# Decoder layer on one core: head-loop products for maxima interleaved, next batch's row moves regrouped, TensorE program written out

### Which function is being tuned?

```python
def attn(x, Wq, Wk, Wv, memory, memory_norm, memory_weight):   # x is layernorm(x)
    q, k, v = x @ Wq.T, x @ Wk.T, x @ Wv.T                      # 4 x 8 query heads of 32; 8 heads of keys and values
    scores = jnp.einsum('bsqhd,bthd->bqhst', qh, kh) * scale
    probs = softmax(scores)
    a_dot = jnp.einsum('bqhst,bthd->bsqhd', probs, vh)
    sigma_q = jax.nn.elu(q.reshape(b, s, 4, 256))
    a_mem = sigma_q @ memory / (sigma_q @ memory_norm)
    return a_dot * (1.0 - w) + a_mem * w                        # w = sigmoid(memory_weight)
...
x = x + attn(_layernorm(x), ...)
x = x + long_convolution(_layernorm(x), k, fside_S2_0, ctx_2048, ctx_2048)
x = x + ffn(_layernorm(x), weight, weight_scale, bias)          # activations rounded to float8, then x_q @ w + bias
```

### What does the change do?

In each step of the head loop the order of TensorE's work goes from maximum 0, scores 0, weighted values, maximum 1, scores 1, maxima 2 and 3 to maximum 0, scores 0, maximum 1, weighted values, maximum 2, scores 1, maximum 3. The statistics of the next batch's rows go from group 3 to stages q1 and q2, and their normalising from group 4 to q4 and q5. The four splits into halves and their turning DMAs go from groups 5 to 7 into the four steps of group 6, with a second buffer (`rq`, free by then) in turn with the first, and a semaphore each. GpSimd's preparation of the filter goes to VectorE in stages k0 and k1 of the first batch, and at the start the memory is loaded ahead of the weights. TensorE's programs for attention and for the last product are written out in full; the other engines keep their loops.

```diff
 SUM_AT = 0
-XN_AT = {(5, 2): 0, (6, 0): 1, (6, 2): 2, (7, 0): 3}
+XN_AT = {(6, 0): 0, (6, 1): 1, (6, 2): 2, (6, 3): 3}
+BN_AT = {"q1": (0, 1), "q2": (2, 3)}
+NORM_AT = {"q4": (0, 1), "q5": (2, 3)}
 W_CHUNK = 2 * P
...
-        xT_in = sem("a_xT_in")
+        xT_in = [sem(f"a_xT_in{i}") for i in range(2)]
...
+        k_zero = sem("a_k_zero")
...
         mixed = eq[:, 0, :]
+        halves_of = [xs[:, :, :], rq[:, :, :].bitcast(F16)]
         kf = sq[0:NHC, :, :].rearrange("p a s -> p (a s)")[:, 0:K_W]
...
                     sp.wait_ge((xn_hi_done, xn_lo_done)[part], n * NS + st + 1)
-                    sp.dma_start_transpose(half[:, :, st * P:(st + 1) * P], halves[:, part, :]).then_inc(xT_in, 16)
+                    sp.dma_start_transpose(half[:, :, st * P:(st + 1) * P], halves[:, part, :]).then_inc(xT_in[st % 2], 16)
...
             sp.dma_start(kf[:, P:P + D], k).then_inc(k_in, 16)
-            for n in range(len(CHUNKS)):
-                sp.dma_start(w_raw(n), W_rows[:, :, w_columns(n)]).then_inc(w_in[n], 16)
             for c in range(2):
...
                 sp.dma_start(mem[:, c, DKV:DKV + 1], memory_norm[c * P:(c + 1) * P, :]).then_inc(mem_in, 16)
+            for n in range(len(CHUNKS)):
+                sp.dma_start(w_raw(n), W_rows[:, :, w_columns(n)]).then_inc(w_in[n], 16)
             for st in range(NS):
                 turn(0, first_halves(st), st)
-            for part, half in enumerate((k_hi, k_lo)):
-                sp.wait_ge(k_step, 3 + part)
-                sp.dma_start(k_pad[:, part, :], half).then_inc(k_out, 16)
-            sp.wait_ge(k_out, 32)
...
                 for n in range(5):
+                    if n == 3 and not has_prev:
+                        for part, half in enumerate((k_hi, k_lo)):
+                            sp.wait_ge(k_step, 2 + part)
+                            sp.dma_start(k_pad[:, part, :], half).then_inc(k_out, 16)
+                        sp.wait_ge(k_out, 32)
                     if n == 1:
...
                         sp.wait_ge(pr_filled, (b + 1) * 12)
-                        turn(b + 1, xs, 0)
-                        turn(b + 1, xs, 1)
+                        turn(b + 1, halves_of[0], 0)
                     sp.wait_ge(freed, b * FILLS + AT["rows", g])
...
                     if g == 7 and has_next:
-                        turn(b + 1, xs, 2)
-                        turn(b + 1, xs, 3)
+                        for st in range(1, NS):
+                            turn(b + 1, halves_of[st % 2], st)
                     if not has_next and 2 <= g < 2 + TOE_AHEAD:
...
-            nc.gpsimd.memset(kf[:, 0:P], 0.0)
-            pool.wait_ge(k_in, 16)
-            nc.gpsimd.tensor_scalar(kf[:, P:P + D], kf[:, P:P + D], T_S, None, ALU.mult).then_inc(k_step, 1)
-            pool.wait_ge(k_step, 1)
-            nc.gpsimd.tensor_tensor(kf[:, P + D:K_W], kf[:, P:K_W - D], kf[:, 3 * P:K_W - D + 2 * P], ALU.add).then_inc(k_step, 1)
-            pool.wait_ge(k_step, 2)
-            nc.gpsimd.tensor_scalar(k_hi, kf, 1.0, None, ALU.mult).then_inc(k_step, 1)
-            pool.wait_ge(k_step, 3)
-            nc.gpsimd.tensor_tensor(k_lo, kf, k_hi, ALU.subtract).then_inc(k_step, 1)
-            pool.wait_ge(k_step, 4)
-
...
                     nc.gpsimd.tensor_tensor(sq[:, t % 4, :], eq[:, t % 2, :], rq[:, t % 2, :], ALU.add).then_inc(sq_done, 1)
+                    if t == 2 and has_next:
+                        norm_scale(b + 1)
...
                                                     ALU.add).then_inc(added, 1)
-                    if g == 3 and has_next:
-                        norm_scale(b + 1)
                 add_mixed(NG - 2, b * FILLS + AT["out", NG - 2])
...
                         scores(g, t, 0)
+                        if more:
+                            score_max(g + 2, t, 1)
                         if last[0] >= 0:
...
                         if more:
-                            score_max(g + 2, t, 1)
+                            score_max(g + 2, t, 2)
                         scores(g, t, 1)
...
                             mem_products(3, t)
-                        if more:
-                            score_max(g + 2, t, 2)
                         if more:
...
-            loop_first_last(pe, nb, 1, batch)
+            for b in range(nb):
+                batch(b, b > 0, b + 1 < nb)
...
                 act.wait_ge(norm_done, n * NS + st + 1)
-                if halves is xs:
-                    act.wait_ge(xT_in, 32 * (n * NS + st))
                 nc.scalar.activation(halves[:, 0, :], xin[:, st, :], ACT.Copy, scale=XN_S).then_inc(xn_hi_done, 1)
...
                         if has_next and (g, t) in XN_AT:
-                            xn_hi(b + 1, xs, XN_AT[g, t])
+                            st = XN_AT[g, t]
+                            act.wait_ge(xT_in[st % 2], 16 * (NS * (b + 1) + 2 * (st // 2)))
+                            if st == 1:
+                                act.wait_ge(sq_done, 8 * (b + 1))
+                            xn_hi(b + 1, halves_of[st % 2], st)
                         if t == SUM_AT and g > 0:
...
                                                 1.0 / (XN_S * W_S), mixw[:, 4:5], ALU.mult, ALU.mult).then_inc(pr_freed, 1)
+                    if has_next:
+                        for st in BN_AT.get(stage, ()):
+                            bn(b + 1, st)
+                        for st in NORM_AT.get(stage, ()):
+                            normalise(b + 1, st)
+                    if stage == "k0" and not has_prev:
+                        dve.wait_ge(k_zero, 1)
+                        dve.wait_ge(k_in, 16)
+                        nc.vector.tensor_tensor(kf[:, P + D:K_W], kf[:, P:K_W - D], kf[:, 3 * P:K_W - D + 2 * P], ALU.add).then_inc(k_step, 1)
+                        dve.wait_ge(k_step, 1)
+                        nc.vector.tensor_scalar(k_hi, kf, T_S, None, ALU.mult).then_inc(k_step, 1)
+                    if stage == "k1" and not has_prev:
+                        dve.wait_ge(k_step, 2)
+                        nc.vector.scalar_tensor_tensor(out=k_lo, in0=kf, scalar=T_S, in1=k_hi, op0=ALU.mult, op1=ALU.subtract).then_inc(k_step, 1)
                     if stage == "k0" and has_prev:
...
                             mem_mix(3, t)
-                        if has_next and g == 3:
-                            bn(b + 1, t)
-                        if has_next and g == 4:
-                            normalise(b + 1, t)
                         if has_next and (g, t) in XN_AT:
-                            xn_lo(b + 1, xs, XN_AT[g, t])
+                            st = XN_AT[g, t]
+                            xn_lo(b + 1, halves_of[st % 2], st)
                         if t == SUM_AT and g > 0:
...
-            quad_loop(pe, nt, tile)
+            for n in range(nt):
+                tile(n, n // 4, n % 4)
```

More of the change, by code:

```diff
@@ L326, in _ @@
             pool.wait_ge(ready, 3)
+            nc.gpsimd.memset(kf[:, 0:P], 0.0).then_inc(k_zero, 1)
             def norm_scale(n):
@@ L407, in batch @@
                 scored = {}
-                pe.wait_ge(xT_in, 32 * NS * (b + 1))
+                for i in range(2):
+                    pe.wait_ge(xT_in[i], 16 * NS * (b + 1))
                 def score_max(g, chunk, c):
```

### Where does the old version spend its time?

The page is one execution under the profiler, slowest core; times in us unless marked ns, Lnnn a source line. Parts: engine busy times, 40 slices in busy tenths (PEclk is TensorE's granted clock), DMA queues, the critical chain, the costliest instruction groups (busy, mean ns, idle before and its releaser), DMA issues. The chain is left out here.

```text
span 6901.9 us, 102676 instructions
## 1 busy us (share of the span) xinstructions
PE 6608.0 (96%) x34052; PEld 2972.8 (43%) x34052; DVE 5296.5 (77%) x6953; ACT 2864.0 (41%) x3697; POOL 3554.7 (52%) x1887
## 2 busy tenths in 40 slices
PE   7999999999999999999979999999999999999899
PEld 3433444334443344334434444444444444444344
DVE  6667655676566765667669999999999999999787
ACT  3344333443334433344344444444444444444211
POOL 3455344544345443454456676666676666666100
PEclk9999999999999999999989999999999999999999
DMA  4221122212222122211222222222222222222577
GB/s 115 72 61 34 52 73 70 61 26 63 73 69 62 25 64 73 68 47 39 65 71 83 82 78 80 72 82 83 82 78 79 74 82 83 83 78 75 138 185 174
DMA packets 416882, 527.23 MB, mean 76 GB/s; under 512 B 232240, under 2 KB 333104, under 8 KB 416368
## 3 DMA queue, kind: packets, MB, share of 16 engines
q1 hardware_dynamic: 416368, 520.36, 26.2%
HBM read 305.30 MB, written 147.29 MB: 66 GB/s over the span
## 5 line engine op out<-in xcount | busy, mean ns | idle before, releaser
L377 POOL TENSOR_TENSOR a_base<-a_base,a_probs 128x1024 f32<-128x1024 f32 x512 | 1233.4, 2439 | 735.0 <-ACT a_probs L624 735.0
L1017 POOL TENSOR_TENSOR c_z<-c_z 128x1024 f32<-128x1024 f32 (+1 forms) x512 | 1094.5, 2138 | 846.8 <-DVE c_z L1292 826.6
L701 DVE TENSOR_REDUCE a_max<-a_ps 128x1 f32<-128x512 f32 x2048 | 1322.6, 684 | 187.5 <-PE a_ps L418 185.4
L1080 PE MATMUL c_y<-c_u_hi,c_toe 128*128 128x512 f16 x3584 | 1359.5, 379 | 8.0 <-DVE c_z L1292 4.7
L1081 PE MATMUL c_y<-c_u_lo,c_toe 128*128 128x512 f16 x3584 | 1359.2, 379 | 0.0
L1082 PE MATMUL c_y<-c_u_hi,c_toe 128*128 128x512 f16 x3584 | 1359.1, 379 | 0.0
L624 ACT ACTIVATE a_probs<-a_score 128x1024 f32<-128x1024 f32 x768 | 783.1, 1024 | 466.0 <-PE a_score L500 427.5
L418 PE MATMUL a_ps<-a_ks,a_qs 96*128 96x512 f16 x2048 | 727.8, 387 | 105.4 <-DVE a_max L701 102.1
L1292 DVE TENSOR_TENSOR c_z<-c_y,c_cT 128x512 f32<-128x512 f32 x1024 | 678.5, 682 | 177.3 <-PE c_y L1082 173.0
L1171 ACT ACTIVATE c_u_hi<-c_u 128x1024 f16<-128x1024 f32 x512 | 539.9, 1054 | 593.0 <-DVE c_u L1266 583.5
L1284 DVE TENSOR_TENSOR c_u_lo<-c_u,c_u_hi 128x1024 f16<-128x1024 f32 x512 | 763.9, 1501 | 3.0 <-ACT c_u_hi L1171 3.0
(11 more groups left out here) (151 smaller groups left out, 10487.3 us busy)
## 6 DMA issues: line engine op xcount, KB each, us to landing
c_toe<-toeplitz_halves SPq DMA_DIRECT2D x64, 704.0 KB, 5.4
a_xin<-in_x SPq DMA_DIRECT2D x64, 512.0 KB, 5.3
a_xres<-in_x SPq DMA_DIRECT2D x16, 2048.0 KB, 8.5
a_qs<-a_qk_hi SPq DMA_DIRECT2D x512, 64.0 KB, 2.0
x_rows<-a_xres SPq DMA_DIRECT2D x16, 2048.0 KB, 8.1
c_xr<-x_rows SPq DMA_DIRECT2D x64, 512.0 KB, 6.9
c_cT<-in_ctx_T SPq DMA_DIRECT2D x64, 512.0 KB, 3.7
c_cr<-in_ctx SPq DMA_DIRECT2D x64, 512.0 KB, 5.2
```

What stands on the lines that cost most here:

```text
L377: nc.gpsimd.tensor_tensor(base[:, g % 2, heads, :], base[:, g % 2, heads, :], block_of(g, t)[:, heads, :], ALU.add).then_inc(added, 1)
L701: nc.vector.reduce_max(maxima[:, g % 2, chunk, c:c + 1], bank[:, :], AX_X).then_inc(freed, 1)
L1017: nc.gpsimd.tensor_tensor(zz[:, :, 0:width], zz[:, :, 0:width], zz[:, :, width:2 * width], ALU.add).then_inc(tree_step, 1)
L1080: nc.tensor.matmul(out[:, :], w_hi, hi[:, cols], start=first, stop=False, skip_group_check=True)
```

### How long did it take before?

| what | value |
|---|---|
| time, median of 3 | 6896.07 us |
| profiled execution, its own time | 6903.68 us |
| its span in the trace | 6901.9 us |
| mean granted TensorE clock, as a share of full speed | 0.982 |
| TensorE busy, share of the span | 6608.0 us, 96% |
| VectorE busy | 5296.5 us, 77% |
| GpSimd busy | 3554.7 us, 52% |
| ScalarE busy | 2864.0 us, 41% |
| L701 VectorE maximum of 128x512, x2048 | 684 ns each |
| L624 ScalarE exponential of 128x1024, x768 | 1024 ns each |
| L418 TensorE product for a maximum, x2048 | 387 ns each, overlapping |

### What was predicted before the run?

TensorE was taken to set the pace in attention. Net 7.3 us for 15 batches (110 us), 33.0 us for the loop's edge and 5 us for spreading made 148 us, shaded to 140: 6756 us, between 6705 and 6825.

### Faster or slower?

Change in run time: -1.0%.

The changed kernel takes 6828.63 us (median; before, in the same runs, 6900.48 us): a ratio of 0.9898, 95% interval 0.9882 to 0.9914, or 72 us less. I had forecast 6756 us with 6705 as the lower and 6825 as the upper bound: the right direction, half the gain, 4 us above the range. The profiled execution took 6829.65 us; its span is 6827.8 us, its mean granted clock 0.988.

The account below looks back on a forecast made before the run.

Parts of the forecast that it names:

- The step that failed: Stages q4 and q5: normalising fits in VectorE's idle 3.8 us per tile; sharing banks with side products costs 1.5 us a batch.
- Row work out of the groups with maxima: Head groups with maxima: moving statistics, normalising and first split of the next rows out gains about 9.8 us a batch.
- the later splits: Groups without maxima: all four splits fall there, one more than before, costing an estimated 1.0 us, one ScalarE pass.
- The loop's edge: TensorE's attention program: writing it out in full drops 33.0 us of waits at the loop's edge, 13 times.
- Spreading the products: Head loop steps: spreading the four products evens VectorE's load, but TensorE limits a plain group; counted as 5 us.
- Startup: Start of the kernel: the changes there were put at zero gain.
- The other side: q4, q5 and group 6: TensorE waits as long as now, straight-line fetch gaps exceed the edge; 6920 us, slower chance 0.03.

### Why was the prediction right in direction and forecast twice the gain?

Some terms first. The projection part of a batch has stages k0, k1, q0 to q7, v0 and v1. From q4 on, small side products stand among TensorE's matmuls, whose results VectorE takes out of three PSUM banks in turn. The head loop behind it has groups 0 to 7, and 0 to 5 make products for row maxima, which use the same banks.

**The main cause.** The kernel became 72 us faster because the statistics, normalising and first split of the next rows left the groups whose maxima VectorE must keep up with, the TensorE program lost its loop edge, and the products were spread: 121, 55 and 18 us by the parts of a batch, of which no run took back the first by itself. It did not become 140 us faster because the normalising, put at the end of stages q4 and q5, stands ahead of the side products of the next stage: that took 121 us. With the statistics and the normalising moved ahead of stages without side products (the normalising to q1 and q2), and nothing else changed, the kernel took 6729.8 us, 98.8 us less.

**The step that failed: "In q4 and q5 side products share the three banks, so I give back 1.5 us a batch."** It measured 8.1 us (q3 to q7, 36.46 us before, 44.53 us after): 121 us in 15 batches and not 22. I named the right place and took it for cheap because VectorE idles 3.8 us per tile, a mean over the projection part. In q4 and q5 it idled 1.66 and 1.56 us, before each tile's low half is written (timeline of VectorE before):

```profile
1611.04 0.69 DVE L759 SCALAR_TENSOR_TENSOR a_qk_lo<-a_score,a_qk_hi 128x512 f16<-128x512 f32 x1 [1.66 <-ACT a_rq L600]
...
1620.48 0.69 DVE L759 SCALAR_TENSOR_TENSOR a_qk_lo<-a_score,a_qk_hi 128x512 f16<-128x512 f32 x1 [1.56 <-ACT a_rq L600]
```

Even that was no room, since the normalising comes behind the low half, just when the next stage's products are queued. The delay of 2.48 us made TensorE wait 2.16 and 3.11 us, 4.6 us more than before; and after 27 of 30 such waits TensorE's granted clock fell from 1.00 to 0.50 for 3.4 us, which by an estimate from these two numbers costs 1.7 us each time. The two together make about 8 us. The same four normalisings, one in each of four stages, cost 2.6 us a batch (6759.9 us): delays of 0.81 us, waits of at most 1.45 us in the batch read, and a clock that stays at 1.00.

**Row work out of the groups with maxima, forecast at 9.8 us a batch, less 1.0 us for the later splits: right.** Against the last batch, which has no row work, groups 1 to 7 were 11.19 us longer before (112.74 to 101.55) and are 3.09 us longer after (103.61 to 100.52): 8.1 us gained where 8.8 were forecast, 121 us in 15 batches.

**The loop's edge, 33 us: the sign right, the size open.** The part from one batch's last sum to the next batch's first tile went from 9.92 to 5.96 us, or 4.3 us for each of the 13 edges against the 2.5 us of the named wait, since the clock was at 0.59 behind it: 55 us. But with the loop put back alone the kernel took 6849.4 us, only 20.8 us more: part of the cost came back elsewhere, where equal waits were followed by the lower clock less often.

**Spreading the products, 5 us: too small.** In the last batch groups 1 to 4 went from 60.91 to 60.08 us, and with the old order put back alone the kernel took 6857.4 us, 28.8 us more. About 19 us of it lies in the groups with maxima and the stretch ahead of them; the rest is the clock, which fell behind an unchanged wait of 2.64 us in group 6 in 15 batches, in the changed kernel in 2. I took TensorE as the limit of a plain group because no wait of it was listed there; 0.2 us a group that no row names was still to be had.

**The sum.** By the parts of a batch: 121 us from the groups, 55 from the edge, 18 from the order, less 121 at q4 and q5, is 73 us; 72 were measured. Against the forecast of 148 us before shading, the normalising is 99 us too little and the groups are 11 too little, while the edge is 22 and the order 13 more: these last two hid part of the miss. Startup, put at zero, moved the first tile by 0.4 us.

**The other side.** The strongest case for a slower kernel, 6920 us, was that TensorE would wait for the moved work as long as before and for fetching straight-line code besides. The first came true in its waits, at q4, q5 and in group 6, without making the kernel slower. Of the second little is seen: the written-out program has no wait for issue at a batch's start, but seven short ones in q4, which the looped programs don't have, 4.1 us in all and 0.9 us at the longest. The Trainium skill, "Runtime: NRT & Kernel Launch", section "Instruction fetch mechanics", says that a taken branch to a page that isn't held must wait for its fetch, while straight-line code is read ahead; the traces agree, with 13 waits of 2.5 us at the loop's edge and none there once it was written out, though no view names a fetch.

### What carries over to other kernels?

Idle time of an engine is room for work only where nothing that the bottleneck waits for stands behind it in that engine's queue: read the room from the stage and the position in the queue, not from a mean per tile. With a ring of a few banks, put extra work in a stage that doesn't use the ring, or else in pieces so short that the clock stays up behind the waits; two pieces of 2.48 us cost 8.1 us a batch here, four of 0.81 us a third of that, and the same two pieces three stages earlier 0.3 us. Where a trace shows TensorE waiting as long as here (2.2 to 3.1 us), look at the granted clock behind the wait too: it can cost more than half as much again (1.7 us).

### What did the runs show of the hardware?

**The same wait is followed by the lower clock in some cases and not in others.** In the kernel with the loop put back, 15 of the 30 waits at q4 and q5 are followed by it, in the changed kernel 27 of 30 of the same length. Two batches of the former have the same wait of 2.2 us behind the first pair of normalisings; the stretches that hold the waits and those behind them (granted clock is the third number from the end) show 0.55 in one and 1.00 in the other.

```profile
733.56:736.16 2.60, 0.44 (x3) 0.02 (x2) 2.53 (x6) 0.00 (x0) 1.13 (x1) 1.00 0.00 0
737.06:740.26 3.20, 3.20 (x10) 1.58 (x9) 1.93 (x5) 0.00 (x0) 0.00 (x0) 0.55 0.02 5
1159.81:1162.41 2.60, 0.44 (x3) 0.02 (x2) 2.53 (x6) 0.00 (x0) 1.13 (x1) 1.00 0.00 0
1163.31:1166.51 3.20, 3.20 (x16) 2.06 (x15) 2.51 (x6) 0.00 (x0) 0.00 (x0) 1.00 0.00 0
```

So an edit early in a batch moves time late in it. With the normalising in q1 and q2, group 6 ends with a wait of 2.64 us for the banks, just as in the changed kernel, and the stretch behind it has a clock of 0.57 (first fence); in the batch read of the changed kernel it stays at 1.00 (second fence). The clock falls there in 12 of 15 batches against 2 of 15, which is the 0.95 us a batch by which groups 5 to 7 of that kernel are longer. What decides when the clock falls stays open.

```profile
1669.30:1673.00 3.70, 3.70 (x18) 0.68 (x18) 1.60 (x5) 0.00 (x0) 1.28 (x1) 0.57 0.77 167
```

```profile
1723.00:1727.00 4.00, 4.00 (x30) 1.13 (x31) 2.16 (x5) 1.06 (x2) 1.67 (x2) 1.00 0.78 167
```

**A split on VectorE takes 1.23 us alone and 3.40 us beside GpSimd.** The timelines of VectorE and of GpSimd at the start of group 6 after the change: the first split ends its work about when GpSimd starts four additions without a break, the second runs inside them.

```profile
1709.07 1.23 DVE L675 SCALAR_TENSOR_TENSOR a_xs<-a_xin,a_xs 128x1024 f16<-128x1024 f32 x1 [3.76 <-ACT a_xs L565]
...
1712.71 3.40 DVE L675 SCALAR_TENSOR_TENSOR a_rq<-a_xin,a_rq 128x1024 f16<-128x1024 f32 x1 [1.62 <-ACT a_rq L565]
```

```profile
1710.36 11.26 POOL L373 TENSOR_TENSOR a_base<-a_base,a_probs 128x1024 f32<-128x1024 f32 x4 [3.24 <-ACT a_probs L618]
```

The Trainium skill, "SBUF — State Buffer", section "Who interferes with whom", says that a VectorE instruction with two inputs in SBUF contends with a GpSimd instruction that reads SBUF; the split reads two, and these rows agree. The wait of 2.64 us in group 6 (40.9 us in all, named after the reciprocal that follows the splits) stands behind these splits; how much of it comes of the overlap was not tried.
